# Keys stored as three parts, the last two groups' stores behind the border, first statistics ahead of the setup, values copied by ScalarE

## The diff under test

The keys go to scratch as three parts instead of six rows; the load of a unit fans them out, with three loads instead of one, and the order of the 48 rows becomes part by part. The stores of groups 6 and 7 are issued after the border, and the load of the fourth unit waits for them. VectorE makes the statistics and the normalisation of group 0 between the two halves of the position setup, and the masks after the last group. GpSimd clears kp_stack and k_stack later. ScalarE copies the values out of PSUM instead of VectorE. Query stores are still three per group.

```diff
-        qv = q_scratch.rearrange("h s c g t -> h (s c) (g t)")
-        kv = k_scratch.rearrange("h s c g t -> h (s c) (g t)")
+        qv = q_scratch.rearrange("h s c g t -> h c s (g t)")
+        kv = k_scratch.rearrange("h s c g t -> h c s (g t)")
+        UNIT_LOADS = 3 + PARTS
...
-            sp.dma_start(k_stack[b][0:48, :], kv[h, :, blk * 2 * UTOK:(blk + 1) * 2 * UTOK])\
-              .then_inc(unit_loaded[b], 16)
+            row = 0
+            for part in range(PARTS):
+                n = K_PARTS.count(part)
+                sp.dma_start(k_stack[b][row:row + n * S0, :],
+                             kv[h, part:part + 1, :, blk * 2 * UTOK:(blk + 1) * 2 * UTOK]
+                             .broadcast_to([n, S0, 2 * UTOK])).then_inc(unit_loaded[b], 16)
+                row += n * S0
+
+        def store_q(sp, g, b):
+
+            at = 0
+            for n in (3, 2, 1):
+                sp.dma_start(q_scratch[:, :, at:at + n, g, :].rearrange("h s c t -> (h s) c t"),
+                             q_part[b][:, 0:n, :]).then_inc(q_stored[b], 16)
+                at += n
+
+        def store_k(sp, g, b):
+            sp.dma_start(k_scratch[:, :, :, g, :].rearrange("h s c t -> (h s) c t"), k_part[b][:, :, :])\
+              .then_inc(k_stored[b], 16)
...
                 def body(g, b, before):
-                    if isinstance(g, int) and g == GROUPS - 2:
-
-                        for parity in range(2):
-                            sp.wait_ge(q_stored[parity], 48 * before)
-                            sp.wait_ge(k_stored[parity], 48 * before)
-                        sp.wait_ge(stack_set, 13)
-                        for n in range(3):
-                            load_unit(sp, 0, n)
+                    if isinstance(g, int) and g >= GROUPS - 2:
+                        return
                     sp.wait_ge(q_third, g + 1)
-                    store(q_scratch, q_part[b], Q_PARTS, g, q_stored[b])
+                    store_q(sp, g, b)
                     sp.wait_ge(k_third, g + 1)
-                    store(k_scratch, k_part[b], K_PARTS, g, k_stored[b])
+                    store_k(sp, g, b)
 
                 over_groups(sp, body)
+
+                for b in range(2):
+                    sp.wait_ge(q_stored[b], 48 * (GROUPS // 2 - 1))
+                    sp.wait_ge(k_stored[b], 16 * (GROUPS // 2 - 1))
+                sp.wait_ge(stack_set, 13)
+                for n in range(3):
+                    load_unit(sp, 0, n)
...
+                    act.wait_ge(v_done, g + 1)
+                    act.activation(V_all[:, :, :, :].rearrange("p (g n) h s -> p g (n h s)", n=GN)[:, g, :],
+                                   V_ps.rearrange("p a c -> p (a c)"), ACT.Copy).then_inc(v_kept, 1)
...
-                    dve.wait_ge(v_done, g + 1)
-                    dve.tensor_copy(
-                        V_all[:, :, :, :].rearrange("p (g n) h s -> p g (n h s)", n=GN)[:, g, :],
-                        V_ps.rearrange("p a c -> p (a c)")).then_inc(v_kept, 1)
-
+
+                set_positions()
                 norm_stats(0)
                 norm(0)
+                split_positions()
                 front(0)
                 over_groups(dve, body, count)
+                set_masks()
...
                 for b in range(2):
-                    sp.wait_ge(q_stored[b], 48 * (GROUPS // 2))
-                    sp.wait_ge(k_stored[b], 48 * (GROUPS // 2))
+                    g = GROUPS - 2 + b
+                    sp.wait_ge(q_third, g + 1)
+                    store_q(sp, g, b)
+                    sp.wait_ge(k_third, g + 1)
+                    store_k(sp, g, b)
...
+                        if isinstance(it, int) and it == 0 and k + 6 == 3:
+
+                            for n in range(2):
+                                sp.wait_ge(q_stored[n], 48 * (GROUPS // 2))
+                                sp.wait_ge(k_stored[n], 16 * (GROUPS // 2))
```

More of the change, by code:

```diff
@@ L358, in load_unit @@
                 sp.dma_start(q_stack[b][half:half + 48, 0:UTOK - shift],
-                             qv[h, :, blk * UTOK + shift:(blk + 1) * UTOK]).then_inc(unit_loaded[b], 16)
-            sp.dma_start(q_content[b][0:48, :], qv[h, :, blk * UTOK:(blk + 1) * UTOK])\
+                             qv[h, :, :, blk * UTOK + shift:(blk + 1) * UTOK]).then_inc(unit_loaded[b], 16)
+            sp.dma_start(q_content[b][0:48, :], qv[h, :, :, blk * UTOK:(blk + 1) * UTOK])\
               .then_inc(unit_loaded[b], 16)
-            sp.dma_start(k_stack[b][0:48, :], kv[h, :, blk * 2 * UTOK:(blk + 1) * 2 * UTOK])\
-              .then_inc(unit_loaded[b], 16)
+            row = 0
[14 more added lines that the diff above has]
+              .then_inc(k_stored[b], 16)
         T_x, T_c, Q_ps = psum[:, 0, :], psum[:, 1, :], psum[:, 2, :]
@@ L381, in _ @@
                 sp.dma_start(WT1[:, :], weights1).then_inc(loaded1, 16)
-                sp.wait_ge(dve_setup, 4)
+                sp.wait_ge(dve_setup, 5)
                 sp.dma_start(kp_scratch.rearrange("a p r -> p a r"), kp_part[:, :, :]).then_inc(kp_stored, 16)
@@ L390, in _ @@
                     for row, part in enumerate(K_PARTS):
-                        sp.dma_start(kp_stack[half + row:half + 48:len(K_PARTS), :, at:at + w],
+                        sp.dma_start(kp_stack[half + row * S0:half + (row + 1) * S0, :, at:at + w],
                                      kv[part, :, :, 0:w]).then_inc(kp_stacked, 16)
@@ L395, in _ @@
                                      bp_part[:, part, 0:w]).then_inc(kp_stacked, 16)
[L397 to L409, removed]
-                def body(g, b, before):
-                    if isinstance(g, int) and g == GROUPS - 2:
-                        for parity in range(2):
-                            sp.wait_ge(q_stored[parity], 48 * before)
-                            sp.wait_ge(k_stored[parity], 48 * before)
-                        sp.wait_ge(stack_set, 13)
-                        for n in range(3):
-                            load_unit(sp, 0, n)
+                def body(g, b, before):
+                    if isinstance(g, int) and g >= GROUPS - 2:
+                        return
                     sp.wait_ge(q_third, g + 1)
-                    store(q_scratch, q_part[b], Q_PARTS, g, q_stored[b])
+                    store_q(sp, g, b)
                     sp.wait_ge(k_third, g + 1)
-                    store(k_scratch, k_part[b], K_PARTS, g, k_stored[b])
+                    store_k(sp, g, b)
                 over_groups(sp, body)
+                for b in range(2):
[4 more added lines that the diff above has]
+                    load_unit(sp, 0, n)
                 sp.wait_ge(kp_stacked, 16 * 18)
@@ L436, in _, with clear @@
                 pool.wait_ge(half_set, 2)
-                pool.memset(kp_stack[:, :, :], 0.0).then_inc(half_set, 1)
-                for b in range(3):
+                def clear(b):
                     pool.memset(k_stack[b][0:64, :], 0.0).then_inc(stack_set, 1)
@@ L451, in body @@
                         front(g + 1)
+                    if isinstance(g, int) and g < 2:
+                        clear(g)
+                        if g == 1:
+                            clear(2)
                     pool.wait_ge(q_second, g + 1)
@@ L459, in _ @@
                 front(0)
+                pool.memset(kp_stack[:, :, :], 0.0).then_inc(half_set, 1)
                 over_groups(pool, body, count)
@@ L485, in body @@
                     act.wait_ge(k_done, g + 1)
-                    passed_since(act, k_stored[b], 48 * before)
+                    passed_since(act, k_stored[b], 16 * before)
                     act.activation(k_part[b][:, 0, :], K_ps.rearrange("p a b -> p (a b)"), ACT.Copy)\
@@ L501, in _ @@
                 count = own["dve"] = Count(dve, dve_own)
[L502 to L511, removed]
                 def split(src, rest, part):
@@ L517, in split @@
                     return dve.tensor_tensor(part[:, 2, :], rest, part[:, 1, :], ALU.subtract)
[L519 to L540, removed]
+                def set_positions():
+                    dve.wait_ge(loaded, 48)
+                    for b in range(3):
+                        dve.tensor_copy(q_stack[b][:, :], cst("bias_on").broadcast_to([P, UTOK])).then_inc(stack_set, 1)
+                    dve.wait_ge(pe_setup, 1)
+                    dve.tensor_copy(peT[:, :], T_x[:, 0:P]).then_inc(dve_setup, 1)
+                    count.step(dve.tensor_tensor(bias_diff[:, :], prm("pb"), prm("cb"), ALU.subtract))
+                    dve.tensor_scalar(bias_rows[:, :], cst("head_rows"), bias_diff[:, :], SCALE0,
+                                      ALU.mult, ALU.mult).then_inc(dve_setup, 1)
+                    dve.wait_ge(pe_setup, 2)
+                    count.step(dve.tensor_copy(kpT[:, :], T_c[:, 0:P]))
+                    dve.sem_inc(dve_setup, 1)
@@ new lines, in split_positions, with set_masks @@
+                def split_positions():
```

(26 more changed lines are left out.)

## What the kernel has to compute

```python
def _L0_xattn_ref(query_seqs, memory_seqs, ...):      # 16 heads of 8
    reference_seqs = jnp.concatenate([memory_seqs, query_seqs], axis=1)
    query = jnp.einsum('nqd,dhs->nqhs', query_seqs, Wq)
    key_content = jnp.einsum('nrd,dhs->nrhs', reference_seqs, Wkc)
    key_position = jnp.einsum('rd,dhs->rhs', positional_encoding, Wkp)
    value = jnp.einsum('nrd,dhs->nrhs', reference_seqs, Wv)
    content = jnp.einsum('nqhs,nrhs->nhqr', query + content_bias, key_content)
    positions = jnp.einsum('nqhs,rhs->nhqr', query + position_bias, key_position)
    positions = rel_shift(positions)
    scores = (content + positions) / np.sqrt(SPH) + token_mask * NEG_INF
    attn = jax.nn.softmax(scores, axis=3)
    out = jnp.einsum('nhqr,nrhs->nqhs', attn, value)
    return jnp.einsum('nqhs,hsd->nqd', out, Wo)
...
x = x + jnp.tanh(g_xattn[0]) * _L0_xattn_ref(_layernorm(x, axis=-1), ctx_1024, ...)
```

## Where the time went without the edit

| | |
|---|---|
| median of three runs | 1058.55 us |
| the profiled execution | 1052.53 us, span 1050.7 us |
| TensorE busy | 820.4 us (78%) |
| VectorE busy | 656.9 us (63%) |
| ScalarE busy | 432.7 us (41%) |
| GpSimd busy | 352.6 us (34%) |
| mean granted clock | 0.894 |
| moved by DMA | 132.55 MB in 127168 packets |

### Profiler output for the unedited kernel

The page is one execution under the profiler, slowest core; times in us unless marked ns, Lnnn a source line. Parts: engine busy times, 40 slices in busy tenths (PEclk is TensorE's granted clock), DMA queues, the critical chain, the costliest instruction groups (busy, mean ns, idle before and its releaser), DMA issues. The chain is left out here.

```text
span 1050.7 us, 32530 instructions
## 1 busy us (share of the span) xinstructions
PE 820.4 (78%) x12147; PEld 669.8 (64%) x12147; DVE 656.9 (63%) x1988; ACT 432.7 (41%) x727; POOL 352.6 (34%) x471
## 2 busy tenths in 40 slices
PE   1874997988989899348998988988987777257990
PEld 1543886877868687235657766765887766256880
DVE  6782775766757577535688899988755434016223
ACT  2451453543535354303434553653434543023450
POOL 4652000000000000011112154444356787525771
PEclk9997999998999999659989998998778999679995
DMA  8688443543535443399999900000223544246664
GB/s 227 220 319 259 135 136 101 144 112 113 141 105 140 118 123 107 110 156 138 141 193 147 104 21 8 17 19 17 66 73 99 145 137 125 58 131 173 169 181 120
DMA packets 127168, 132.55 MB, mean 126 GB/s; under 512 B 14221, under 2 KB 98066, under 8 KB 126896
## 3 DMA queue, kind: packets, MB, share of 16 engines
q1 hardware_dynamic: 122480, 122.09, 50.6%
q0 software_dynamic: 4544, 8.44, 2.4%
HBM read 75.27 MB, written 56.10 MB: 125 GB/s over the span
## 5 line engine op out<-in xcount | busy, mean ns | idle before, releaser
L757 ACT ACTIVATE probs<-psum 128x1024 f32<-128x1024 f32 x64 | 129.2, 2018 | 96.8 <-PE psum L842 96.8
L1308 ACT ACTIVATE hE<-psum,w 128x128 f32<-128x128 f32 x312 | 89.2, 368 | 160.5 <-PE psum L1792 160.5
L817 PE MATMUL psum<-q_stack,window 128*128 128x16 bf16 x4096 | 132.3, 192 | 0.0
L817 PEld LDWEIGHTS psum<-q_stack,window 128*128 128x128 bf16 x4096 | 126.5, 100 | 0.1
L1776 PE MATMUL psum<-sums,hE 128*128 128x128 f32 x624 | 92.8, 295 | 22.6 <-DVE xe L1594 18.3
L1199 POOL DMA_INDIRECT y_rows<-y,y_at x78 | 79.6, 1020 | 85.5 <-DVE y L1584 69.2
L807 PEld LDWEIGHTS psum<-q_content,k_stack 128*128 128x128 bf16 x2048 | 81.4, 100 | 31.9 <-issue 10.7
L1776 PEld LDWEIGHTS psum<-sums,hE 128*128 128x128 f32 x624 | 80.8, 202 | 29.6 <-issue 18.3
L738 POOL COPY v_now<-V_all 128x128 f32 (+1 forms) x64 | 18.9, 297 | 239.2 <-PE psum L833 239.2
L1792 PE MATMUL psum<-xe,w 128*128 128x128 f32 x624 | 90.0, 291 | 11.1 <-POOL w L1209 5.8
L1584 DVE TENSOR_TENSOR y<-psum,w 128x128 f32<-128x128 f32 x78 | 22.7, 291 | 113.7 <-PE psum L1776 79.9
(11 more groups left out here) (246 smaller groups left out, 1603.6 us busy)
## 6 DMA issues: line engine op xcount, KB each, us to landing
sums<-w2e SPq DMA_DIRECT2D x78, 256.0 KB, 2.7
x_rows<-RT SPq DMA_DIRECT2D x2, 8256.0 KB, 73.7
k_stack<-k_scratch SPq DMA_DIRECT2D x64, 192.0 KB, 3.3
os_scratch<-o_sum SPq DMA_DIRECT2D x64, 128.0 KB, 3.8
k_scratch<-k_part SPq DMA_DIRECT2D x8, 768.0 KB, 4.5
q_stack<-q_scratch SPq DMA_DIRECT2D x64, 96.0 KB, 2.2
q_content<-q_scratch SPq DMA_DIRECT2D x64, 96.0 KB, 2.7
q_stack<-q_scratch SPq DMA_DIRECT2D x64, 95.9 KB, 2.3
```

What stands on the lines that cost most here:

```text
L757: act.activation(probs[(k + 1) % 2][:, :].rearrange("p (n i) -> p i n", n=BLK), S_ps[(k + 1) % 3].rearrange("p a (i n) -> p (a i) n", n=BL ...
L817: mm = pe.matmul(sv[:, i // 32, i % 32, :], wnd[:, SEQ - 1 - i:SEQ - 1 - i + KEYS], qi[:, i, :], start=False, stop=False, skip_group_check ...
L1308: ins = act.activation(hE[j % 2][:, c, :], hidden(b, j)[:, c * P:(c + 1) * P], ACT.Relu, bias=b1[:, c:c + 1])
```

## On the chip

Change in run time: +3.6%.

The kernel after takes 1095.32 us, the median of four runs (1091.38 to 1099.54), against 1057.74 us before. The ratio is 1.036, with a 95% interval of 1.0311 to 1.041: it is slower by 3.6%. The span of the profiled execution grew from 1050.7 to 1097.7 us.

A forecast was written before the change was run, and what follows sets the result against it. The first part, to about 98 us, was held bound by DMA issuing at its end and before that by a 7.7 to 8.3 us group loop. 10.9 us gained less 2, about 9 us, gave 1049.5 us, range 1043 to 1056.

The forecast's parts named there:

- Two more issues per unit fit the queue's slack in the 4.5 us per unit.: In the attention: six loads a unit instead of four still fit the DMA-issuing queue's time per unit, costing nothing.
- The way to the other side: In the attention: six small loads a unit become the bound, 0.3 us on 64 units, 19 us; 1068.5 us; slower 0.06.
- The border: End of the first part: the attention begins at about 87 us instead of 97.8, 10.9 us earlier.
- The arithmetic: End of the first part: GpSimd's last key part ends near 85.7 us instead of 87.9; 1.6 us and 0.6 us saved.
- The 18 loads ahead of the border: Before the attention: the queue issues 18 unit loads instead of 12, after group 5's smaller store; ready near 86 us.
- The fourth unit: Early attention: its loads follow eight late stores, arriving 15.7 us after the border; TensorE wanted them at 13.7; costs 2 us.
- four terms: Behind the border: eight stores take about 5 us to issue, 4.5 to land; six loads about 2.6 and 3.3.
- The start: Group 0 starts about 5 us sooner; position rows keep the queue until 36.1 us, group 2 awaits its buffer; 1.6 us saved.
- the copy of the values: First part: VectorE's copy is not in the 7.7 to 8.3 us loop per group, so moving it saves almost nothing.

## Review

### Why the prediction was wrong

The forecast was 1049.5 us, with a chance of 0.06 for slower. The kernel took 1095.32 us.

**The main cause** is the time that the SyncE queue needs to issue, that is to start, the transfers of a unit. A unit is one head on one block of 16 sequences; SyncE issues its loads and its output store. In the kernel before it issues for 1.87 us per unit, in the kernel after for 5.10 us, 5.9 us with the gaps, against the 4.5 us that TensorE needs. The median step from one unit to the next went from 4.62 to 5.73 us. With the new layout and loads alone, put on the kernel before, the time was 1101.65 us; with only them taken back from the kernel after, it was 1060.24 us; with all seven transfers of a unit kept and two of them issued by ScalarE, 1063.01 us.

**The step that failed: "Two more issues per unit fit the queue's slack in the 4.5 us per unit."** There was slack (the queue waited 154.5 us for other engines over the attention), but the issues were mis-sized. The forecast charged for two more loads at about the price of the old ones (it puts six loads at 2.6 us, 0.43 us each). But the change also altered the pattern of every load: the query loads had been one run of 48 rows and became 6 times 8 rows. Three query loads went from 1.18 to 2.54 us, and the key loads from 0.32 to 2.16 us. The growth is 3.2 us per unit and not 0.8 us. With the three query loads put back to one run of rows, and six loads a unit kept, one run took 1047.68 us; that kernel pairs query rows with the wrong key rows, but its transfers and matmuls have the same sizes. After the first step, the 62 further steps between units take 360.2 us instead of 317.6 us: 42.6 us.

**The way to the other side** that the forecast named was this mechanism: six small loads a unit make the queue, or their landing, the bound. The queue it was; in the kernel with the query loads put back the DMA engines were busier than in the kernel after (41.6% against 31.8% of 130 to 380 us), and it was quick. It was priced at 0.3 us a unit, 19 us in all, and measured 42.6 / 62 = 0.69 us a unit. It should have had far more than a chance of 0.06. The trace of the kernel before had dearer loads in it, those of the position rows, each to every sixth row of its target:

```profile
23.66 4.35 SPq L391 DMA_DIRECT2D kp_stack<-kp_scratch  x6
```

That is 0.73 us a load. Six loads a unit at that price and a store at 0.37 us make 4.7 us, over TensorE's 4.5 us, so the slack was the thing to doubt.

**The border: 10.9 us forecast, 6.3 us measured.** Three sizes were off. The arithmetic was to end 2.2 us earlier and ended 0.9 us earlier. The 18 loads ahead of the border, at the forecast's 0.43 us each, come to 8 us and took 13.3 us (77.59 to 90.92 us), by the same dearer patterns. And the masks, which VectorE now makes after the last group, end at 89.7 us; the forecast left them out. In the kernel with the old layout put back the loads were all issued by 85.3 us, and the attention still began only at 90.5 us, right behind the masks. This is VectorE's end of the first part in the kernel after:

```profile
84.86 3.87 DVE L549 COPY k_stack<-mask_first 64x2048 bf16<-64x2048 bf16 x3
...
89.35 0.35 DVE L554 SCALAR_TENSOR_TENSOR mask_parts<-mask_second,CST,mask_rest 128x128 bf16<-128x128 bf16 x1
```

The three copies took 1.90 us in the kernel before, and 3.87 us here, where GpSimd's third key part runs beside them for 2.1 us.

**The fourth unit: 2 us given back in the forecast, 8.6 us measured as a wait.** Its loads come behind the stores of the last two groups, which are now issued behind the border. That mechanism was right, and its four terms were too small. Its queue and TensorE in the kernel after:

```profile
98.66 0.96 SPq L381 DMA_DIRECT2D k_scratch<-k_part  x1
104.93 1.72 SPq L360 DMA_DIRECT2D q_stack<-q_scratch  x2
106.69 0.72 SPq L362 DMA_DIRECT2D q_content<-q_scratch  x1
107.46 1.93 SPq L367 DMA_DIRECT2D k_stack<-k_scratch  x3
...
113.90 1.03 PE L830 MATMUL psum<-q_content,k_stack 128*128 128x32 bf16 x16 [8.57 <-DMA k_stack<-k_scratch]
```

The stores took 8.0 us to issue (91.6 to 99.6 us; forecast 5) and 5.3 us more until the load could start (forecast 4.5); its issue took 4.5 us (forecast 2.6) and its landing as long again (forecast 3.3). The load was there 22.4 us after the border, not 15.7 us; the forecast's own four terms add up to 15.4. The first step between units became 15.06 us instead of 4.60 us, 10.5 us more. Even with the cheap loads back this wait was 7.3 us, as much as the border had gained there: beside the old layout the earlier border brought nothing, because the fourth unit needs the stores soon.

**The start: five us earlier, as forecast from the earlier statistics, but lost again for another reason.** Group 1's first key part came at 29.84 us instead of 34.89. The forecast held that the position rows keep the queue until 36.1 us and that group 2 then waits for a buffer. But the queue was free at 32.5 us, as the new row order lets each position load write eight rows in a run instead of every sixth row, and the loads got cheaper, 2.12 us for six instead of 4.35:

```profile
23.89 2.12 SPq L410 DMA_DIRECT2D kp_stack<-kp_scratch  x6
```

What held group 2 was its normalisation:

```profile
31.68 4.60 DVE L230 TENSOR_SCALAR xn<-X,moments,rstd 128x128 f32<-128x128 f32 x4 [2.44 <-issue]
...
32.09 3.54 POOL L445 MEMSET k_stack<- 64x2048 bf16 x2
```

In the kernel before this group of four took 1.32 us. GpSimd now clears two k_stack buffers in this moment. The normalisations of groups 0 and 1 also took longer beside a clearing: 3.73 us beside 2.65, and 2.80 beside 1.80, where the kernel before needed 1.32 and 1.31. No run took the clearings away, so this cause rests on the overlaps alone. TensorE sat idle for 4.75 us until the normalisation was done, and from 38 to 42 us its granted clock was 0.50, the lower of its two levels (1.2 GHz), where the kernel before had 0.71 over the same stretch. So group 2's first key part came at 44.09 us, against 44.26 us before, and the five us were gone. The Trainium skill, page "SBUF — State Buffer", section "Who interferes with whom", says that a VectorE tensor_scalar can take a port pair shared with GpSimd, and that the one that comes second then blocks until the other is through. The trace agrees in size: the normalisation began at 31.68 us and finished only at 36.3 us, after the clearing had ended at 35.6 us.

**What held:** the forecast said that the copy of the values, moved from VectorE to ScalarE, is not in the loop that sets the pace of the groups. No run moved it alone, but without it on VectorE the loop from group to group stays 7.7 us, as it mostly was, from one key residual to the next in the kernel after:

```profile
68.98 1.21 DVE L588 TENSOR_TENSOR kr<-psum,k_part 128x1024 f32<-128x1024 f32 x1
...
76.66 1.21 DVE L588 TENSOR_TENSOR kr<-psum,k_part 128x1024 f32<-128x1024 f32 x1
```

The sum as measured: 6.3 us less at the border, 10.5 us more at the fourth unit, 42.6 us more over the other units, 0.2 us more in the rest, 47.0 us of span.

### What to carry to other kernels

A queue that issues DMAs is an engine with a busy time of its own: add up the issue times of one iteration, and hold the sum against the pace of the bound engine, before adding a transfer to it. When a layout changes, do not take a load's issue time over from the old one; the same bytes in the same rows cost twice as much to issue here once the rows no longer lay at a single stride. And when work is moved behind a border, ask which of its results is needed first there, and how soon: here, with the old layout put back, the gain at the border and the wait for the fourth unit were equal.

### What the runs showed of the hardware

The issue time of a load went by its pattern and hardly by its size. A run of 48 rows at one stride mostly cost 0.31 to 0.42 us once the loop ran, for 96 KB as for 192 KB; 6 times 8 rows cost 0.72 to 0.83 us. The three key loads of a unit in the kernel after show it in one place (durations in ns, minimum, median, maximum):

```profile
L367 SPq DMA_DIRECT2D k_stack<-k_scratch x3: 306/705/761, 238.4 to 240.3; - x3
```

Two of them repeat a part three times and twice (24 and 16 rows from 8) and cost 0.76 and 0.71 us; the one that cost 0.31 us is the last, 8 plain rows at one stride (issued at 240.30 us). So 8 plain rows cost as much as 48, and 24 repeated rows more than twice that.

The 6 times 8 pattern of the query loads was cheaper for the DMA engines. From 130 to 380 us the kernel before moved:

```profile
DMA packets 19023, 30.48 MB, mean 122 GB/s; under 512 B 3804, under 2 KB 12124, under 8 KB 18965
...
q1 hardware_dynamic: 18965, 29.56, 43.9%
```

and the kernel with one key load of 6 times 8 rows:

```profile
DMA packets 17740, 31.58 MB, mean 126 GB/s; under 512 B 1963, under 2 KB 10600, under 8 KB 17680
...
q1 hardware_dynamic: 17680, 30.62, 37.5%
```

It moved more bytes in fewer packets, half as many of them under 512 B, in a smaller share of the engines' time. The kernel that put only the query loads back to one run of rows had 3728 packets under 512 B again, so it is the pattern of the query loads that halves them.

In the kernel with one key load of 6 times 8 rows 50 of the 63 steps between units took at most 4.7 us, against 34 in the kernel before and 38 in the one with the whole layout undone. Whether the calmer DMA engines are why TensorE's steps were disturbed less often, and why this kernel is the quickest at a ratio of 0.9906, stays open. They are not the whole reason: with the small packets back and 40 such steps, the kernel with the query loads put back took 1047.68 us in its one run, nearly as little. Without the first, its steps between units took 310.8 us, against 307.6 us here and 316.6 us with the whole layout undone.
